# A fused graph network: where the step maxima are negated, and how the head's leaky nonlinearity is made

## The edit

Three things change. The negation of each step's two maxima moves from GpSimd to VectorE, as a maximum over an axis of one element with the output negated. The leaky nonlinearity becomes one ScalarE operation, written straight to the buffer that two operations made together, so that the small buffer between them (1,024 words) and one of the two scaled biases go; a statistics area that shared its place moves to the next buffer. And almost all lags are set anew, with the turns of all engines in other places.

```diff
-ARENA = 39424
+ARENA = 38400
...
-    "late_rows": 2.8, "left": 1.7, "scores": 4.25, "turn": 8.1, "times_values": 12.3, "add_h2": 14.65,
-    "head_out": 13.55, "rows": 9.85,
-
-    "later_square": 6.35, "later_root": 9.95, "early_square": 17.0, "early_root": 17.9, "double_high": 0.05, "late_relu": 3.3, "high_0": 8.15, "left_high": 1.8, "exps": 5.65, "probs_low": 8.4, "u_high": 12.7,
-    "cat_small": 13.65, "keep_high": 15.25, "rows_sb": 10.5,
-
-    "later_sum": 3.05, "later_var": 7.25, "later_inverse": 17.1, "early_sum": 14.8, "early_var": 17.95, "early_inverse": 18.3, "low_0": 9.45, "rows_low": 11.05, "left_low": 2.45, "recip": 6.95, "scale_max": 5.0, "probs_high": 8.9, "u_low": 13.55,
-    "cat": 14.45, "keep_low": 16.9, "take_out": 14.35, "leaky": 17.5,
-
-    "columns": 3.55, "send": 12.4,
-
-    "later_center": 5.9, "later_scale": 16.9, "early_center": 16.8, "early_scale": 20.3, "halves_2": 7.65, "double_low": 0.5, "negate": 5.5, "norm": 7.35, "add_x": 18.0,
+    "late_rows": 0.15, "left": 0.75, "scores": 3.15, "turn": 7.05, "times_values": 11.9, "add_h2": 14.0,
+    "head_out": 12.45, "rows": 8.65,
+
+    "later_square": 3.3, "later_root": 11.1, "early_square": 15.3, "early_root": 18.4, "double_high": 0.05, "late_relu": 5.05, "high_0": 8.2, "left_high": 2.55, "exps": 5.9, "probs_low": 8.45, "u_high": 13.35,
+    "rectify": 14.2, "keep_high": 16.5, "rows_sb": 10.45,
+
+    "later_sum": 1.2, "later_var": 11.2, "later_inverse": 11.8, "early_sum": 13.5, "early_var": 17.1, "early_inverse": 17.45, "low_0": 9.5, "rows_low": 10.6, "left_low": 2.9, "recip": 6.95, "scale_max": 5.1, "probs_high": 8.8, "u_low": 13.55,
+    "keep_low": 18.4, "take_out": 14.2, "leaky": 16.1,
+
+    "columns": 6.3, "send": 15.75,
+
+    "later_center": 14.2, "later_scale": 17.2, "early_center": 13.75, "early_scale": 19.6, "halves_2": 8.65, "double_low": 1.9, "negate": 5.25, "norm": 7.7, "add_x": 17.3,
...
-            def negate(at, l):
-                r = l % RING
-                wait_at_ends(pool, "s_exp", at.base + l - RING + 1)
-                pool.wait_ge(S["s_max"], at.twice + 2 * l + 2)
-                pool.tensor_scalar(negm[:, r, :], mx[:, r, :], -1.0, None, ALU.mult).then_inc(S["s_neg"], 1)
...
-            def cat_small(at, u):
-                wait_at_ends(act, "c_sb", at.ctwice + 2 * u)
+            def rectify(at, u):
+                wait(act, "h2_ps", at.ubase + u - 1)
                 wait(act, "o_ps", at.ubase + u + 1)
                 for e in (0, 1):
                     h = 2 * (u % 4) + e
-                    act.activation(CS[:, e, :], product_of(u)[e], ACT.Identity, bias=bhS[:, h:h + 1], scale=SLOPE)\
-                        .then_inc(S["c_small"], 1)
+                    act.activation(C32[:, u % 2, e, :], product_of(u)[e], ACT.Prelu, bias=bhP[:, h:h + 1],
+                                   alpha=SLOPE).then_inc(S["c_sb"], 1)
...
-                wait_at_ends(dve, "s_neg", at.base + l - RING + 1)
                 wait_at_ends(dve, "s_ps", at.base + l + 1)
...
+            def negate(at, l):
+                r = l % RING
+                wait(dve, "s_exp", at.base + l - RING + 1)
+                wait(dve, "s_max", at.twice + 2 * l + 2)
+                dve.reduce_max(negm[:, r, :], mx[:, r, :].unsqueeze(2), mybir.AxisListType.X, negate=True).then_inc(S["s_neg"], 1)
...
-            def cat(at, u):
-                wait_at_ends(dve, "h2_ps", at.ubase + u - 1)
-                for e in (0, 1):
-                    h = 2 * (u % 4) + e
-                    wait(dve, "c_small", at.ctwice + 2 * u + e + 1)
-                    dve.scalar_tensor_tensor(C32[:, u % 2, e, :], product_of(u)[e], bhP[:, h:h + 1], CS[:, e, :],
-                                             ALU.add, ALU.max).then_inc(S["c_sb"], 1)
```

More of the change, by code:

```diff
@@ L40 @@
     y_ps y_hi y_lo s_ps s_max s_neg s_exp s_rec s_norm t_ps p_low p_high masked
-    av_ps u_hi u_lo o_ps bhs c_small c_sb h2_ps h2_hi h2_sb
+    av_ps u_hi u_lo o_ps bhs c_sb h2_ps h2_hi h2_sb
     pm_rows xv2 xvh xvl no_ps g2 lr r1
@@ L106, in build @@
         bhP = sb("bhP", [P, H], F32)
-        bhS = sb("bhS", [P, H], F32)
         GH = sb("GH", [P, H // 2, P], F16)
@@ L148, in build @@
         UH = part(N, F16).rearrange("p (q n) -> p q n", q=2)
+        first_of_ul = top[0]
         UL = part(N, F16).rearrange("p (q n) -> p q n", q=2)
-        first_of_cs = top[0]
-        CS = part(2 * N).rearrange("p (e n) -> p e n", e=2)
         YH = part(N, F16).rearrange("p (q n) -> p q n", q=2)
@@ L180, in build @@
         stat_0 = at(first_of_xv2, NB * 8 * B).rearrange("p (c i k b) -> p c i k b", c=2, i=NB, k=8)
-        stat = at(first_of_cs, NB * 8 * B).rearrange("p (c i k b) -> p c i k b", c=2, i=NB, k=8)
+        stat = at(first_of_ul, NB * 8 * B).rearrange("p (c i k b) -> p c i k b", c=2, i=NB, k=8)
         PS = ctx.enter_context(nc.psum_tensor("PS", [P, 8, N], F32))
@@ L529, in early_scale @@
                     ln_scale(1, 0, 2 * (u - 5) + 1)
-            attention(pool, [(norm, "norm"), (negate, "negate"), (halves_2, "halves_2")],
+            attention(pool, [(norm, "norm"), (halves_2, "halves_2")],
                       [(double_low, "double_low"), (later_center, "later_center"), (later_scale, "later_scale")],
@@ L641, in _ @@
             act.wait_ge(S["ld_b"], LD_B)
-            act.activation(bhS[:, :], bhT[:, :], ACT.Copy, scale=SLOPE * P_SCALE).then_inc(S["bhs"], 1)
             act.activation(bhP[:, :], bhT[:, :], ACT.Copy, scale=P_SCALE).then_inc(S["bhs"], 1)
-            act.wait_ge(S["bhs"], 2)
+            act.wait_ge(S["bhs"], 1)
             def double_high(at, u):
@@ L737, in _ @@
                       [(left_high, "left_high"), (u_high, "u_high"),
-                       (cat_small, "cat_small"), (keep_high, "keep_high"), (double_high, "double_high"), (late_relu, "late_relu"),
+                       (rectify, "rectify"), (keep_high, "keep_high"), (double_high, "double_high"), (late_relu, "late_relu"),
                        (later_square, "later_square"), (later_root, "later_root")],
@@ L1054, in early_inverse @@
                     ln_inverse(1, 0, 2 * (u - 5) + 1)
-            attention(dve, [(scale_max, "scale_max"), (recip, "recip"), (probs_high, "probs_high"), (low_0, "low_0")],
-                      [(left_low, "left_low"), (u_low, "u_low"), (cat, "cat"),
+            attention(dve, [(scale_max, "scale_max"), (negate, "negate"), (recip, "recip"), (probs_high, "probs_high"), (low_0, "low_0")],
+                      [(left_low, "left_low"), (u_low, "u_low"),
                        (keep_low, "keep_low"), (later_sum, "later_sum"), (later_var, "later_var"),
```

## What the kernel has to compute

```python
def gat_layer(x, graph, W, b):
    h = x @ W
    s = jnp.einsum('bnd,bmd->bnm', h, h) * graph
    s = jnp.where(s == 0.0, NEG_INF, s)
    a = jax.nn.softmax(s, axis=2)
    return jnp.einsum('bnm,bmd->bnd', a, h) + b
heads = jax.vmap(lambda W, b: gat_layer(flow_x, graph, W, b))(Wh, bh)      # 8 heads, 64 -> 128
cat = jnp.moveaxis(heads, 0, 2).reshape(B, N, H * D)                       # 16 graphs, 512 nodes
x = jax.nn.leaky_relu(cat, negative_slope=0.01)
out = gat_layer(x, graph, W_out, b_out)
return jax.nn.leaky_relu(out, negative_slope=0.01)
```

## The kernel as it stood

| | before |
|---|---|
| median of 3 runs | 1169.3 us (1166.79 to 1170.76) |
| the profiled execution, its own time | 1171.57 us |
| its span in the trace | 1169.7 us |
| TensorE busy | 1009.2 us (86%) |
| VectorE busy | 955.1 us (82%) |
| GpSimd busy | 854.0 us (73%) |
| ScalarE busy | 821.6 us (70%) |

### One profiled run, no edit

How to read it: one execution, slowest core, us unless ns; L and a number is a source line. 1 busy time by engine, 2 the same in 40 slices (tenths; PEclk the granted TensorE clock), 3 DMA queues, 4 the chain that set the end, 5 groups by cost and what they waited for, 6 DMA issues and landing times.

```text
span 1169.7 us, 29594 instructions
## 1 busy us (share of the span) xinstructions
PE 1009.2 (86%) x10440; PEld 579.3 (50%) x10440; DVE 955.1 (82%) x2275; ACT 821.6 (70%) x1850; POOL 854.0 (73%) x1238
## 2 busy tenths in 40 slices
PE   5986888889888898998989998898989987679986
PEld 5642455445444454454454454544545555466544
DVE  2564899988889988988989898898989978967665
ACT  4334788878867788888888887887878876632322
POOL 2023888888878788888888888888888889841251
PEclk9998999999989999999999999999999999889998
DMA  8001535554455646545545456565564454300011
GB/s 148 2 1 37 91 74 92 94 89 78 87 80 86 96 77 97 96 89 100 85 92 100 83 95 97 82 101 91 80 109 77 89 86 81 64 11 1 1 28 46
DMA packets 343828, 88.06 MB, mean 75 GB/s; under 512 B 342144, under 2 KB 343168, under 8 KB 343680
## 3 DMA queue, kind: packets, MB, share of 16 engines
q1 hardware_dynamic: 340064, 84.10, 42.4%
q10 hardware_dynamic: 3616, 2.07, 0.9%
HBM read 4.33 MB, written 2.10 MB: 5 GB/s over the span
## 4 chain that ended last, share of the span: by engine, by line
POOL 34%; PE 28%; DVE 13%; issue 12%; ACT 10%; DMA 1%; SPq 1%; DVEq 0%; ACTq 0%; POOLq 0%
POOL arena L489 16%; POOL arena L502 7%; PE PS L1171 7%; ACT arena L665 7%; POOL arena L499 4%; PE PS L1141 4%; POOL negm L483 4%; PE PS L1282 4%; DVE arena L975 3%; PE PS L1319 3%; PE PS L1272 3%; PE PS L1300 2%; DVE arena L1006 2%; PE PS L1328 2%; PE PS L1352 2%
## 5 line engine op out<-in xcount | busy, mean ns | idle before, releaser
L665 ACT ACTIVATE arena<-arena,negm 128x512 f32<-128x512 f32 x576 | 409.7, 714 | 145.2 <-POOL negm L483 144.0
L489 POOL TENSOR_SCALAR arena<-arena,rinv 128x512 f32<-128x512 f32 x576 | 426.5, 740 | 91.0 <-DVE rinv L986 51.6
L975 DVE CUSTOM_DVE_ANT_0 arena<-PS,ADJX 128x512 f32<-128x512 f32 x576 | 372.2, 684 | 6.2 <-PE PS L1282 4.8
L1282 PE MATMUL PS<-arena 64*128 64x512 f16 x1728 | 240.4, 382 | 0.0
L1272 PE MATMUL PS<-MASK,IM 64*128 64x512 bf16 x1152 | 178.3, 385 | 40.9 <-DVE mx L975 40.9
L502 POOL TENSOR_TENSOR arena<-arena 128x512 f16<-128x512 f32 x144 | 166.6, 1178 | 6.2
L1282 PEld LDWEIGHTS PS<-arena 64*128 64x128 f16 x1728 | 91.9, 96 | 99.8 <-issue 6.0
L1300 PEld LDWEIGHTS PS<-ident,arena 64*128 64x128 f32 x2304 | 85.3, 141 | 101.6 <-issue 101.6
L483 POOL TENSOR_SCALAR negm<-mx 128x2 f32<-128x2 f32 x288 | 103.8, 360 | 36.5 <-DVE mx L975 12.1
L1300 PE MATMUL PS<-ident,arena 64*128 64x64 f32 x2304 | 104.3, 231 | 30.1 <-POOL arena L489 28.2
L1319 PE MATMUL PS<-arena,X 128*64 128x256 f32 x1024 | 124.6, 385 | 3.5 <-DVE arena L994 2.7
(11 more groups left out here) (136 smaller groups left out, 1451.5 us busy)
## 6 DMA issues: line engine op xcount, KB each, us to landing
arena<-arena SPq DMA_TRANSPOSE x320, 3.1
X<-in_x_dram SPq DMA_DIRECT2D x16, 128.0 KB, 6.4
out_dram<-X SPq DMA_DIRECT2D x8, 256.0 KB, 2.6
arena<-in_adj_dram ACTq DMA_DIRECT2D x1, 1024.0 KB, 6.1
arena<-in_L_gnn_Wh_dram ACTq DMA_DIRECT2D x2, 256.0 KB, 8.1
arena<-in_L_gnn_W_out_dram ACTq DMA_DIRECT2D x1, 256.0 KB, 9.6
arena<-in_L_gnn_weight_dram ACTq DMA_DIRECT2D x2, 80.0 KB, 6.9
arena<-in_L_gnn_net_params_dram SPq DMA_DIRECT2D x2, 32.0 KB, 6.2
```

The costliest lines, as they stand in the source:

```text
L489: last = pool.tensor_scalar(E[:, r, e, :], E[:, r, e, :], rinv[:, r, e:e + 1], P_SCALE, ALU.mult, ALU.mult)
L665: last = act.activation(E[:, r, e, :], E[:, r, e, :], ACT.Exp, bias=negm[:, r, e:e + 1], accum_out=rsum[:, r, e:e + 1])
L975: dve.tensor_tensor_reduce(out=E[:, r, e, :], in0=scores_of(l)[e], in1=ADJX[:, l % NB, :], scale=1.0, scalar=-3.0e38, op0=ALU.mult, op1=AL ...
L1282: last = pe.matmul(bS[e], left_part[r, u % 2, block], right, start=False, stop=(way == 2), tile_position=(F * e, 0))
```

## Forecast, written ahead of the run

It took no single engine as the bound: four fixed orders, the longest and the handovers set the pace. VectorE's net 49 us less 5 us gave 44 us; 60% of it, 27 us, gave 1142 us, range 1112 to 1172.

## On the chip

The edit saved 1.7% of the run time.

The kernel after takes 1147.9 us (1145.49 to 1148.42, median of 4 runs), the kernel before 1168.05 us in the runs beside it: a ratio of 0.9832, with a 95% interval of 0.9806 to 0.9857. It is faster by 20 us. The profiled execution took 1145.49 us by itself, and its span is 1143.7 us.

What follows compares the result with a forecast made beforehand.

Steps and rivals of the forecast that it cites:

- The prices: New operations: VectorE's reduction at 161 ns like its reciprocal, 0.64 us a unit; ScalarE's one operation at the old 675 ns.
- the rival of a load around each nonlinearity: ScalarE, head units: a table load around each new nonlinearity adds that much per unit; called weaker; slower in all 0.17.
- The exponentials' wait for the negation: ScalarE waits 89.6 us of 600 for GpSimd's negation; the prediction said this wait shortens.
- The rival that the reduction's own waits would eat the gain: VectorE's order: 0.35 us for each of 288 steps cancels the 44 us, giving 1180 us; slower in all 0.17.
- the 0.16 us: Assumed cost of VectorE's new reduction in each step, taken from the reciprocal over the same two columns, 161 ns.
- the ceiling: VectorE's net 0.77 us a unit, 49 us over 64 head units, less 5 us for 32 output steps: 44 us.
- The 60%: Share of VectorE's 44 us assumed to reach the kernel's end: 27 us, so 1142 us.
- GpSimd's relief: GpSimd loses the negations, 70.5 us in 600 us, at a mean of 367 ns each, held up by others.
- The reservation that was right: Steady stretch: TensorE, busy 107.8 of 120 us, is as full as VectorE and loses no work, against the gain.

## Looking back

### Why the prediction came out right in its direction, and where its sum was off

The prediction was 1142 us in a range of 1112 to 1172; measured were 1147.9 us, and a gain of 20 us where 27 were forecast.

**The main cause, as measured.** The gain comes from relieving two full engines at once. With the head's nonlinearity as one operation alone, the kernel took 1162.0 us (6.2 us less than its 1168.16); with the negation on VectorE alone, 1166.05 us (2.1 us less, not told from nothing); with both, and the lags of before, 1150.01 us (18.2 us less). The first alone takes 39 of 323 busy us from VectorE in a stretch of 360 us, but GpSimd stays at 318 and holds the chain. The second alone takes 22 us from GpSimd, but adds 8 to VectorE. Only together do both fall to 299 us, and only then does TensorE, whose work doesn't change, stand idle clearly less: 29 us of 360, where it was 34 or 33 in the other three. The new lags add some 2 us by the medians, which the intervals don't separate from zero.

**What held.** The prices: the negating reduction takes 155 ns where its neighbour, the reciprocal, gave 161; the one operation takes 676 ns where the old half took 675. ScalarE loads a table six times in the kernel before and six times after, so the rival of a load around each nonlinearity didn't happen. The exponentials' wait for the negation, 89.6 us of 600, went to 2.2 us. The rival that the reduction's own waits would eat the gain (0.35 us a step) didn't come true either, but the 0.16 us was too low: with the 0.11 us of idle time ahead of it a reduction takes about 0.26 us of VectorE's order, 76 us over 288 steps in place of 46.

**The step that failed: the ceiling was taken from VectorE alone.** The prediction worked out 44 us from VectorE's net work and took 60% of that. Measured are 20 us, 46% of it. But the 44 us weren't VectorE's to give: freeing VectorE of 1.41 us a unit, 90 us over 64 units, without charging it with the negations, brought 6.2 us, since GpSimd (106 busy us of 120, where VectorE had 107) was as long an order. GpSimd's relief was named in the prediction, and didn't enter the sum. The 60% had no row behind it, so that the forecast came within 6 us is in part luck. Nor would the fullest engine alone have given the number: that was TensorE before and after (326 busy us of 360, then 333), it lost no work, and by that rule nothing would have been gained. What the change bought is less idle time of TensorE, 34.5 us of 360 before and 26.8 after, and busy times alone don't say how much of it goes.

**The reservation that was right: TensorE is as full and loses no work.** It leads the chain in the kernel after with 50% (28% before). Leaving out a third of the score products, 0.86 us a unit of TensorE's order, brought 1134.93 us, and cutting VectorE's copies of the turned rows, 0.8 us a unit, 1143.11 us. Beside the kernel before at 1165.8 us these are 2.6% and 2.1%, where the whole change gave 1.7%. So TensorE is now the tightest, but not alone: a fifth of what was taken from it came out. With the products left out the other three engines stand at 305 to 313 busy us of 360, TensorE at 320, and part of the rest went to the clock, four units taking 47.9 us in place of 46.7 where it had fallen for a part. How the remainder divides between GpSimd, VectorE and the handovers stays open.

### What to carry to other kernels

Where several engines are equally full, the work taken off one of them is only a ceiling: ask which of the others stays as full, and whether the fullest will wait less. Two changes that bring 6 and 2 us alone can bring 18 together, so neither is to be dropped for its measurement alone. Before moving a tiny operation between engines, look at what it waits for and what stands behind it in the fixed order: the same negation, put back on GpSimd ahead of the row scaling in lags made without it, took the kernel to 1452.76 us. That its place did this is argued from the waits, not shown. And once TensorE has more idle time, look at its granted clock before counting a saving there.

### What the hardware showed that was not expected

**A stall between VectorE and GpSimd that changed its victim.** In the kernel before, GpSimd's negation takes 217 ns at the least and 360 ns in the mean of all 288 (367 from 300 to 900 us). The timeline before shows one that took 1.06 us:

```profile
622.54 1.48 POOL L489 TENSOR_SCALAR arena<-arena,rinv 128x512 f32<-128x512 f32 x2
...
623.41 1.68 DVE L955 TENSOR_TENSOR arena<-arena 128x1024 f16<-128x1024 f32 x1
...
624.10 1.06 POOL L483 TENSOR_SCALAR negm<-mx 128x2 f32<-128x2 f32 x1
625.12 1.03 POOL L499 CAST arena<-arena 128x1024 f16<-128x1024 f32 x1
```

The negation ends when VectorE's subtraction, which reads two tensors in SBUF, ends. The subtraction itself started while GpSimd still scaled rows and took 1.68 us, where its shortest takes 1.22. The cast behind the negation runs free, in 1.03 us. After, with no negation there, the cast itself meets the subtraction:

```profile
617.51 1.23 DVE L946 TENSOR_TENSOR arena<-arena 128x1024 f16<-128x1024 f32 x1
...
617.71 1.92 POOL L491 CAST arena<-arena 128x1024 f16<-128x1024 f32 x1
```

The cast takes 0.89 us longer. In the lags of before, the median cast takes 1.03 us with the one operation alone and 1.87 us with the negation alone moved, so the missing negation does it, not the new lags. Over the kernel, 288 negations took 103.8 us where 288 times 217 ns is 62.5, so about 41 us were stall; after, 72 casts take 119.2 us where 72 times 1.03 us is 74.2, so about 45 us are stall. GpSimd's busy time fell by 62.5 us (854.0 to 791.5). That this is the figure of the free negations is in part chance: besides the negations (103.8 us less) and the casts (43.4 more), the row scaling took 21.4 us less (740 to 703 ns each), and sixteen subtractions of the columns 13.4 us more. VectorE's own subtractions went from 1461 to 1310 ns in the mean, 11 us in all. So the stall moved from the negations to the casts at about its old size, and shrank on VectorE. The Trainium skill (SBUF — State Buffer, section "SBUF: two separate sides") states that VectorE and GpSimd share one pair of ports under an exclusive lock: a VectorE operation with two SBUF inputs and a GpSimd operation that reads SBUF can't both have it, whichever starts first holds it for the whole instruction, and the other is fully blocked. The trace agrees: the 1.06 us negation ends 0.07 us after the subtraction.

**A lower clock came behind a short wait for a DMA, and oftener with less TensorE work.** With a pass of the scores left out, windows of four units show a mean granted clock of 1.00 or of 0.96, and one of the latter takes about 1 us longer (47.9 us, where the full ones take 46.7 to 47.0); three of them stand in the stretch from 583 to 727 us (the kernel after has one at 0.97 between 448 and 690 us), and the four timed runs of that kernel were the slower, the lower their mean clock was (0.968 with 1129.18 us to 0.955 with 1141.12 us). In these four windows the clock fell right behind 1.8 to 1.9 us in which TensorE stood idle for a DMA; the other windows have such a wait too, of 1.57 to 2.03 us, and kept the full clock, so the wait alone doesn't decide it. With the negation back on GpSimd, where TensorE was busy for only 272 us of 360, the mean clock was 0.91:

```profile
440.00:800.00 360.00, 272.18 (x2816) 149.68 (x2816) 212.44 (x560) 228.16 (x517) 236.76 (x333) 0.91 0.37 68
```

The Trainium skill (TensorE: Matmul & The Clock Gate, section "Part 1: The HAM clock gate") states that half rate is the default state and that activity releases it. These rows agree in direction, since the kernels with less TensorE work, or with more idle time, had more such stretches; a kernel without the DMA wait, at a steady clock, was not tried.
